# Reordering the second layer norm and the expert tail of a hybrid block: two products for one, two pair sums for one

**Trace summary.** The page is one execution under the profiler, slowest core; times in us unless marked ns, Lnnn a source line. Parts: engine busy times, 40 slices in busy tenths (PEclk is TensorE's granted clock), DMA queues, the critical chain, the costliest instruction groups (busy, mean ns, idle before and its releaser), DMA issues.

```text
span 88.6 us, 1936 instructions
## 1 busy us (share of the span) xinstructions
PE 80.4 (91%) x734; PEld 52.3 (59%) x734; DVE 58.7 (66%) x153; ACT 40.6 (46%) x94; POOL 20.6 (23%) x31
## 2 busy tenths in 40 slices
PE   4899999999899999899489799999999899999790
PEld 1268775464665665346245566876756545789680
DVE  1149996999989999564644366529326969999210
ACT  4040297988738710567368762333753242001100
POOL 6050004998699107910000000000000000000000
DMA  2994000000000000000000000000000000001001
GB/s 19 367 435 167 0 0 0 0 0 0 7 0 4 0 7 0 4 7 0 0 0 0 0 0 7 0 0 0 0 7 0 0 0 0 0 7 33 30 0 59
DMA packets 1305, 2.57 MB, mean 29 GB/s; under 512 B 144, under 2 KB 784, under 8 KB 1296
## 3 DMA queue, kind: packets, MB, share of 16 engines
q1 hardware_dynamic: 1152, 2.31, 7.2%
q10 hardware_dynamic: 144, 0.14, 0.5%
HBM read 2.19 MB, written 0.26 MB: 28 GB/s over the span
## 4 chain that ended last, share of the span: by engine, by line
PE 52%; DVE 23%; ACT 12%; issue 6%; DMA 4%; ACTq 0%; DVEq 0%
PE banks L1006 7%; DVE lmat L1159 6%; DVE pre L1152 4%; DMA pa<-in_pa 4%; PE banks L675 3%; PE banks L929 3%; DVE conv L1090 3%; PE banks L974 3%; PE banks L754 2%; PE banks L581 2%; PE banks L692 2%; PE banks L913 2%; PE banks L897 2%; DVE lmat L1380 2%; PE banks L662 2%
## 5 line engine op out<-in xcount | busy, mean ns | idle before, releaser
L574 PE MATMUL banks<-warm 128*128 128x512 bf16 x36 | 10.9, 422 | 1.2 <-DVE warm L1072 1.2
L1159 DVE TENSOR_TENSOR_SCAN lmat<-banks,data 128x512 f32<-128x512 f32 x8 | 9.8, 1219 | 0.8 <-PE banks L675 0.7
L1006 PE MATMUL banks<-pa,lmat 128*128 128x128 f32 x56 | 6.8, 277 | 0.0
L1006 PEld LDWEIGHTS banks<-pa,lmat 128*128 128x128 f32 x56 | 6.5, 192 | 0.1
L574 PEld LDWEIGHTS banks<-warm 128*128 128x128 bf16 x36 | 3.4, 106 | 4.8 <-issue 1.4
L301 POOL TENSOR_TENSOR data<-pa,dt_dir 128x512 f32<-128x512 f32 x4 | 4.0, 1042 | 7.9 <-DVE da L1139 7.9
L1380 DVE TENSOR_TENSOR lmat<-banks,wtok 128x256 f32<-128x256 f32 (+1 forms) x12 | 5.5, 506 | 0.2
L974 PE MATMUL banks<-pd,h 32*128 32x256 f32 x32 | 5.2, 397 | 0.1
L1165 DVE TENSOR_TENSOR mmat<-banks,lmat 128x512 f32<-128x512 f32 x8 | 5.4, 669 | 0.0
L301 POOL TENSOR_TENSOR data<-pb,dt_dir 128x512 f32<-128x512 f32 x4 | 5.0, 1262 | 0.0
L510 ACT ACTIVATE data<-banks 128x384 f32<-128x384 f32 x8 | 3.4, 491 | 3.0 <-PE banks L913 2.9
(11 more groups left out here) (201 smaller groups left out, 178.2 us busy)
## 6 DMA issues: line engine op xcount, KB each, us to landing
pc<-in_pc SPq DMA_DIRECT2D x1, 962.5 KB, 5.8
pb<-in_pb SPq DMA_DIRECT2D x1, 446.0 KB, 3.9
pd<-in_pd SPq DMA_DIRECT2D x1, 336.0 KB, 6.2
x<-in_x SPq DMA_DIRECT2D x1, 256.0 KB, 3.2
out<-fin SPq DMA_DIRECT2D x4, 64.0 KB, 1.6
pa<-in_pa ACTq DMA_DIRECT2D x1, 133.5 KB, 3.4
```

Of the source, the lines that this page charges most:

```text
L574: pe.matmul(bank[scratch][:, :], warm[:, 0:P], warm[:, :], start=True, stop=True)
L1006: mm = pe.matmul(o, mix[:, k, e, :, :], packs["ident"], start=False, stop=(e == terms - 1))
L1159: dve.tensor_tensor_scan(lmat[:, i, :], dab_bank, data1[:, i, :, :].rearrange("p q t -> p (q t)"), 0.0, ALU.mult, ALU.add).then_inc(S["sca ...
```

**Old kernel.**

| | us |
|---|---|
| median of 3 runs | 89.81 (89.72 to 90.68) |
| the profiled execution | 90.41 |
| its span, first to last instruction | 88.6 |
| TensorE matmuls busy | 80.4 (91% of the span) |
| VectorE busy | 58.7 (66%) |
| ScalarE busy | 40.6 (46%) |
| last VectorE instruction ends to the end of the span | 2.0 |

**Reference program.**

```python
x = _L0_conv_ref(x, ...)
t = _to_tokens(x)
t = t + _L1_attn_ref(_ln_t(t), W_Q, W_K, W_V)
t = t + _L1_ffn_ref(_ln_t(t), router_w, router_b, expert_w, expert_b)

def _ln_t(v, eps=1e-05):
    m = jnp.mean(v, axis=-1, keepdims=True)
    s = jnp.var(v, axis=-1, keepdims=True)
    return (v - m) / jnp.sqrt(s + eps)

def _L1_ffn_ref(x, router_w, router_b, expert_w, expert_b):
    router_probs = softmax(x @ router_w + router_b)
    top_p, top_i = top_k(router_probs, 2)
    top_p = top_p / sum(top_p)
    expert_out = einsum('bnd,edc->bnec', x, expert_w) + expert_b
    return einsum('bnk,bnkc->bnc', top_p, gathered)   # the two chosen
```

**Change tried.** Five edits, all behind the scores of half 1.

1. Half 0: `centre2(0)` moves between `less_max(5)` and `less_max(6)` on TensorE, and the square of half 0 between the exponentials of images 5 and 6 on ScalarE. The warm-up matmul ahead of `variance2(0)` goes.
2. Half 1: the centred value is made from two products into the same bank, `centre` by `x1` and `centre` by `o_n`, in place of one by `t2[1]`. VectorE's add for `t2[1]` moves to the end. The copy of the centred value moves from VectorE to ScalarE, behind the square. One warm-up matmul goes.
3. `variance2(1)` stands behind one expert instead of two.
4. Of the six warm-up matmuls behind `weights_turned(0)` four stay. The bias of half 0 and both residual products stand between experts 5 and 6.
5. VectorE sums block 2 in pairs too, between the fifth and the sixth of its eight block products, and `mixed(2)` adds four terms. `w_copy(1)` stands ahead of `store_copy(1)` on ScalarE.

```diff
@@ ScalarE
-            for b in range(BQ, B):
-                probabilities(b)
+            probabilities(4)
+            probabilities(5)
             ln2_square(0)
+            probabilities(6)
+            probabilities(7)
             ln2_root(0)
             inverse_sums(1)
             ln2_square(1)
+            act.wait_ge(S["cen2_ready"], 1)
+            act.activation(cen2[:, 1, :], cen2_bank[:, 0:L], ACT.Copy).then_inc(S["cen2_ready"], 1)
             gap_exp(0)
             second_exp(0)
             ln2_root(1)
...
             store_copy(0)
+            w_copy(1)
             store_copy(1)
-            w_copy(1)
@@ TensorE
-            def centre2(bh):
-
-                pe.wait_ge(S["t2_ready"], bh + 1)
-                if bh == 0:
-                    pe.wait_ge(S["nmax_ready"], B)
-                else:
-                    pe.wait_ge(S["cen2_ready"], 1)
-                pe.matmul(cen2_bank[:, 0:L], packs["centre"], t2[:, bh, :], start=True, stop=True).then_inc(S["cen2_done"], 1)
+            def centre2_first():
+
+                pe.wait_ge(S["t2_ready"], 1)
+                pe.wait_ge(S["nmax_ready"], B)
+                pe.matmul(cen2_bank[:, 0:L], packs["centre"], t2[:, 0, :], start=True, stop=True).then_inc(S["cen2_done"], 1)
+
+            def centre2_input():
+
+                pe.wait_ge(S["x1_ready"], BH)
+                pe.wait_ge(S["cen2_ready"], 1)
+                pe.matmul(cen2_bank[:, 0:L], packs["centre"], x1[:, 1, :], start=True, stop=False)
+
+            def centre2_attended():
+
+                pe.wait_ge(S["o_n_ready"], BH)
+                pe.matmul(cen2_bank[:, 0:L], packs["centre"], o_n[:, 1, :], start=False, stop=True).then_inc(S["cen2_done"], 1)
...
             def mixed(k):
 
                 o = mixed_bank[k][:, 0:Q]
-                if k == NBLK - 1:
-                    pe.wait_ge(S["last_summed"], 1)
+                if k >= NC:
+                    pe.wait_ge(S["pairs_summed"], k - NC + 1)
                 else:
-                    pe.wait_ge(S["mix_ready"], BQ if k < NC else 2 * BQ)
-                terms = E // 2 if k == NBLK - 1 else E
+                    pe.wait_ge(S["mix_ready"], BQ)
+                terms = E // 2 if k >= NC else E
...
-            for b in range(BQ, B):
-                less_max(b)
-            centre2(0)
+            less_max(4)
+            less_max(5)
+            centre2_first()
+            less_max(6)
+            less_max(7)
             route_bias(0)
-            keep_warm(1, 5)
             variance2(0)
             attend(1)
             route(0)
             experts(0)
             experts(1)
-            pe.wait_ge(S["l2_ready"], 1)
-            keep_warm(1, 5)
-            centre2(1)
+            centre2_input()
+            centre2_attended()
             experts(2)
+            variance2(1)
             experts(3)
-            variance2(1)
             route_bias(1)
             pe.wait_ge(S["cen2_ready"], BH)
             keep_warm(4, 4)
             route(1)
             weights_turned(0)
             pe.wait_ge(S["l2_ready"], BH)
-            keep_warm(6, 5)
+            keep_warm(4, 5)
             experts(4)
             experts(5)
+            expert_bias(0)
+            residual_term(0)
+            residual_term(1)
             experts(6)
             experts(7)
-            expert_bias(0)
-            residual_term(0)
             mixed(0)
             weights_turned(1)
-            residual_term(1)
             mixed(1)
             expert_bias(1)
             mixed(2)
@@ VectorE
-            def residual(bh):
+            def attended(bh):
 
                 dve.wait_ge(S["rden_ready"], bh + 1)
                 dve.tensor_tensor(o_n[:, bh, :], half(bank[O_BANK[bh]], 0), rden[:, bh, :], ALU.mult).then_inc(S["o_n_ready"], 1)
+
+            def residual(bh):
                 dve.wait_ge(S["o_n_ready"], bh + 1)
                 dve.tensor_tensor(t2[:, bh, :], o_n[:, bh, :], x1[:, bh, :], ALU.add).then_inc(S["t2_ready"], 1)
...
+            attended(0)
             residual(0)
...
             find_rank1(0)
-            residual(1)
+            attended(1)
             find_best1(0)
...
             find_is2(0)
-            ln2_centred(1)
             find_rank2(0)
...
-            for k in (2, 3):
-                for q in range(BQ):
-                    weighted(q, [k])
+            def sum_pairs(k):
+                dve.wait_ge(S["mix_ready"], BQ * k)
+                dve.tensor_tensor(mix[:, k, 0:E // 2, :, :], mix[:, k, 0:E // 2, :, :], mix[:, k, E // 2:E, :, :], ALU.add)\
+                   .then_inc(S["pairs_summed"], 1)
+
+            for q in range(BQ):
+                weighted(q, [2])
+            weighted(0, [3])
+            sum_pairs(2)
+            for q in range(1, BQ):
+                weighted(q, [3])
+            residual(1)
+            sum_pairs(3)
+
             def finish(k):
...
-            dve.wait_ge(S["mix_ready"], 3 * BQ)
-            dve.tensor_tensor(mix[:, 3, 0:E // 2, :, :], mix[:, 3, 0:E // 2, :, :], mix[:, 3, E // 2:E, :, :], ALU.add)\
-               .then_inc(S["last_summed"], 1)
+            dve.wait_ge(S["t2_ready"], BH)
             dve.wait_ge(S["fin_ready"], NC)
             finish(2)
             finish(3)
```

More of the change, by code:

```diff
@@ L212, in program @@
             "p2_ready psum2_ready w1_ready wexp_ready pick2_ready either_ready w_ready wt_done "
-            "wt_copied e_done mix_ready last_summed mixed fin_ready".split())
+            "wt_copied e_done mix_ready pairs_summed mixed fin_ready".split())
         S = {n: sem(n) for n in names}
```

**Effect.** Change in run time: -2.5%.

| | before | changed |
|---|---|---|
| median of 5 runs, us | 89.81 | 87.94 |
| ratio to before, 95% interval | | 0.975 (0.970 to 0.979) |
| the profiled execution, us | 90.41 | 91.21 |
| its span, us | 88.6 | 89.4 |
| its mean granted clock | 1.00 | 0.95 |

A forecast was written before the change was run, and what follows sets the result against it. TensorE's queue bounds the tail and half 1's router chain decides when block 2 and 3 products exist. The last add done at 84.08 against 86.56 gains 2.5 us: 89.81 - 2.5 = 87.3 us, range 86.6 to 88.5.

The forecast's parts named there:

- the second half: Half 1's centre, square and variance: `variance2(1)` 1.02 us earlier at 69.74, `h2(1)` 1.05 us earlier at 71.40.
- A: Tail: TensorE stays the bound; 87.8 us with 1.0 us lost, 88.3 with 1.5; chance 0.15.
- B: Edits ahead of `h2(1)` give nothing (late exponentials or a waiting product): `h2(1)` stays at 72.45, 88.35 us; chance 0.12.
- First half: Half 0: `variance2(0)` starts at 64.33, a gain of 0.29 us, with `h2(0)` at 66.03; bounds 0 and 0.45.
- The two centre products: Half 1: product with `o_n` ends at 69.25 against 69.76; 0.43 us extra buys off add, wait and warm-up.
- VectorE's tail: Eight products 2.75 us, two pair sums 0.69 each, `t2[1]` add 0.43, less about 0.05 overlap: done at 82.5.
- Only one expert (1.07 / 2 = 0.53 us) now stands ahead of the variance: Half 1, TensorE: one expert takes 0.53 us, so `variance2(1)` starts with the square's result at 69.74, against 70.76.
- the sum for `route(1)`: TensorE: variance and bias slots 0.99, expert 3 0.53, four warm-ups 0.85; `route(1)` starts at 72.15 instead of 72.93.
- The copy on ScalarE: Half 1: copy of the centred value, 0.38 us by the nearest row, hidden with 0.2 us to spare.
- The middle: VectorE from `h2(1)` to the first block 2 product keeps 6.61 us; that product starts at 78.01.
- The bound passed to VectorE: Tail: TensorE is done with block 2 about 0.5 us before VectorE's last sum at 82.5.
- C: Slower: fewer warm-ups drop TensorE's clock from 2.4 to 1.2 GHz, doubling 5.8 us of work: 92.6 us; chance 0.05.

The follow-up runs named there:

- e1: The changed kernel, unchanged, profiled again at the full clock: 22.33 us from `o_n(0)` to the last add, against 24.41 before the change.
- e8: The changed kernel with the first half in its old order: 22.50 us from `o_n(0)` to the last add, against 22.33 changed.
- e10: e9 with `route_bias(0)` moved from ahead of `variance2(0)` to behind `attend(1)`: 21.78 us from `o_n(0)` to the last add, 0.18 longer than e9.
- e7: The changed kernel with half 1's centre product made by one product from `t2[1]`, its add behind `o_n(1)`: 22.30 us from `o_n(0)` to the last add, against 22.33.
- e4: The changed kernel with experts 2 and 3 both ahead of `variance2(1)`: ratio to before 0.978 (0.968 to 0.989), 22.34 us from `o_n(0)` to the last add.
- e3: The changed kernel with `variance2(1)` ahead of experts 2 and 3: ratio to before 0.972 (0.954 to 0.990), 21.81 us from `o_n(0)` to the last add.
- e6: The changed kernel with `w_copy(1)` behind `store_copy(1)` on ScalarE, as before: 22.66 us from `o_n(0)` to the last add, against 22.33 changed.
- e5: The changed kernel without block 2's pair sum, `mixed(2)` adding eight terms: 22.96 us from `o_n(0)` to the last add, against 22.33 changed.
- e11: e9 without the eight warm-up matmuls around `route(1)`: 26.27 us from `o_n(0)` to the last add, 4.7 more than e9.
- e9: e3 with the `t2[1]` add moved from VectorE's tail into its idle time before `h2(1)`: 21.60 us from `o_n(0)` to the last add.

**Why the prediction was right, and where it was off.**

The forecast was 87.3 us in 86.6 to 88.5, the median 87.94. The direction, the mechanism of the tail and its new bound came out; the gain was smaller than forecast (1.9 us against 2.5 by the medians, 2.08 against 2.47 by the distance). The mechanism of the second half did not come out: 0.66 us of its 1.05 were missing. That the time is inside the range all the same is in part luck. Tail terms that I had too large gave 0.27 us back, and the range was drawn into rivals A and B; the sum by itself had 86.8 to 87.9.

1. **First half.** 0.29 us forecast, 0.18 measured (e1), 0.17 by undoing it (e8). TensorE's work ahead of `variance2(0)` is not exactly the same: the last `less_max` record starts 0.20 us ahead of `route_bias(0)` now (66.22 and 66.42 in e1), where the centre product started 0.11 behind it (63.34 and 63.45 before), and the other starts between new neighbours make up 0.02. The exponentials, which I had put at 0.15 us of slack (64.8 against 64.95), had 0.08 (e10).
2. **The two centre products.** The square was forecast 0.51 us earlier and came 0.38 earlier, of which 0.18 is the first half. Against one product they are worth 0.2 us at the square and nothing at the end (e7). What they save there, the add costs again in VectorE's tail, 0.34 us to the next start. My sum had that add in the tail with 0.43, but I wrote of the first part alone that the product "buys off" the add, and gave it 0.22 us.
3. **The step that failed: "Only one expert (1.07 / 2 = 0.53 us) now stands ahead of the variance".** 1.07 us is what a pair takes. The four records of each expert use 32 rows of the array, another 32 for each of the images of a half (`r` in `experts`), and in the profile the eight records of a pair take 1.07 us (e4), the four of one alone 1.05 (e1). The mean of a group had hidden that the two ran beside each other: the records of a pair start in twos (e4). So `variance2(1)` did not start with the square's result but 0.51 us later. `h2(1)` gained 0.39 us instead of 1.05: 0.5 of the missing 0.66 is this, 0.1 the first half. e3 gives the 0.52 us back by the order alone. The same step was in the sum for `route(1)`: expert 3, alone again, and the bias product take 1.06 us to the next start (73.33 to 74.39 in e1) where I had 0.89, so `route(1)` started at 11.07 us, as before the change, and not at 10.29.
4. **The copy on ScalarE** ran at 72.04 for 0.38 us, hidden, as forecast. What the Trainium skill (ScalarE: Activation LUTs, Rules for kernel authors) says of elementwise work did not matter here; ScalarE's row stayed below VectorE's 0.42.
5. **The middle** kept its length: 6.60 us from `h2(1)` to the first block 2 product, 6.61 forecast.
6. **VectorE's tail** took 4.28 us instead of 4.50. The products follow each other without a gap, and the add overlaps its neighbours: 84.60 - 84.26 = 0.34 us to the next start.
7. **The bound passed to VectorE**, with 0.25 us of slack on TensorE instead of 0.5 (e6). The last sum is done at 85.28, the last add starts 1.25 us later; I had 1.3. The bias matmuls no longer wait for the turned copy (0.33 us, e6), and block 2 in pairs is worth 0.63 (e5).

The account of the distance: 0.66 us for `h2(1)`, less 0.22 for VectorE's tail, less 0.05 behind it: 0.39 us over the forecast, 22.33 against 21.94. Taken off the median, 2.08 us would give 87.7; the 0.2 us to 87.94 are within the spread of the executions (87.61 to 88.24).

**The rivals.** A did not happen, but was nearer than I thought: 0.25 us of slack. B did not happen as a whole, but six tenths of the gain at `h2(1)` were missing, and for a reason that is neither of its two (exponentials, a waiting product). C did not happen in the changed kernel, and e11 shows that its mechanism is real: with the eight remaining warm-up matmuls gone from e9, the granted clock halves and the kernel is slower than before. I had priced it at 5.8 us of doubled work; e11 lost 4.7 us against e9. The change removed four warm-ups, and the granted clock stayed at 1.00 in e1 and e4; in the first profile its 0.95 begins at 10 us, far ahead of them. My ground against C, that real products replace the warm-ups, would have been wrong for the other eight. The Trainium skill (TensorE: Matmul & The Clock Gate, Part 1) says that activity is what lifts the lower level. e11 agrees in that the clock fell where TensorE had less to do.

**What to carry to other kernels.**

Before you halve the time of a group of matmuls, look at which rows of the array each one uses. Here two on different groups of 32 rows ran beside each other, and splitting such a pair cost 0.52 us at the end. When a stall is cut out of one engine's queue, write down its slack against the next one in each edit; here the 0.25 us of TensorE and the 0.08 us of ScalarE decided which further edits gave anything (e9) and which gave nothing (e10). Warm-up matmuls are a matter of trial, one group at a time, with the granted clock in view: four of twelve could go without a loss of clock, all of them could not.

**What the runs showed of the hardware.**

The start of the kernel falls in one of two lengths, and the kernels of the changed order, alike in this part, had both. The timeline of TensorE's first convolution products, in the kernel before and in e1 (these products are the same code in both):

```profile
6.33 3.72 PE L592 MATMUL banks<-o1p,diag 128*128 128x256 f32 x16
```

```profile
6.88 5.52 PE L596 MATMUL banks<-o1p,diag 128*128 128x256 f32 x16
```

The same 16 records take 3.72 us in one execution and 5.52 in another. Seven of the fourteen profiles had the short form, all with 3.72 us, and seven the long one, 5.14 to 5.52 us; the changed kernel and its variants had either, and both profiles of the kernel before the short one, so that it can have the long one too is not shown. In the short form the records start 0.22 us apart. In all seven long forms five to seven of the first gaps are 0.43 us, and behind these they are 0.22. The six warm-up matmuls at the start of the trace take 0.43 us each in all fourteen profiles, against 0.21 later. Both are a factor of two, that of 1.2 to 2.4 GHz, so by the spacing TensorE starts at the lower level, and in the long form this level reaches into the convolution. The column of the granted clock does not show it: it is 1.00 in this stretch in both, so this rests on the spacing alone. What decides between the two forms was not found. With the long form `o_n(0)` starts at 63.83 to 64.60 us, with the short one at 61.51 to 62.24, on the mean 2.3 us earlier. This is more than the whole change, and it is why the comparison here goes by a distance inside the trace.

e11 is the only profile in which the column itself shows the lower level: the clock fell at 74 us, after a stretch (68 to 72 us) in which TensorE was busy for 3.21 us of 4 and while it was busy for 3.34 of 4, and it came back only at 84 us, although TensorE was busy all the time from 76 us on. In e9 TensorE was busy for 3.37 us of 4 in the first of these stretches and for all 4.00 in the second, and the clock stayed at 1.00. No single wait of TensorE between 68 and 76 us in e11 was longer than 0.5 us.
